# Joint relu and exp over the key and query banks, split statistics, and two-deep last groups in a fused attention and expert kernel

**Profiler page.** One profiled execution on the slowest core, in us unless ns is written; L12 is line 12 of the kernel. 1 busy time (PEld: TensorE's weight loads), 2 busy tenths in 40 slices (PEclk: granted clock), 3 DMA queues, 4 the chain that ended last, 5 costly groups with the idle time before them and its releaser, 6 DMA issues.

```text
span 896.7 us, 18991 instructions
## 1 busy us (share of the span) xinstructions
PE 766.1 (85%) x5580; PEld 714.9 (80%) x5581; DVE 436.7 (49%) x1145; ACT 365.6 (41%) x858; POOL 419.8 (47%) x484
## 2 busy tenths in 40 slices
PE   3878279888888877687599999999999999999992
PEld 2766268777677765566599999999999999999992
DVE  3567187878686877543233333333333333333430
ACT  3766265455645420100144434444443444344340
POOL 4237766473727256100036364555445364554644
PEclk7899698999999986766699999999999999999997
DMA  4436355455545343221789999999999999999973
GB/s 153 130 126 202 125 192 176 157 194 163 199 153 179 122 148 126 90 75 65 229 243 255 254 260 258 245 275 248 258 244 262 259 247 253 248 272 249 261 185 40
DMA packets 82113, 175.32 MB, mean 196 GB/s; under 512 B 10386, under 2 KB 42132, under 8 KB 82068
## 3 DMA queue, kind: packets, MB, share of 16 engines
q1 hardware_dynamic: 47700, 128.16, 44.0%
q0 software_dynamic: 27168, 37.70, 20.9%
q10 hardware_dynamic: 7200, 8.92, 3.6%
HBM read 120.28 MB, written 54.46 MB: 195 GB/s over the span
## 4 chain that ended last, share of the span: by engine, by line
PE 57%; DVE 11%; DMA 10%; ACT 8%; issue 6%; POOL 5%; SPq 1%; POOLq 1%; ACTq 0%; DVEq 0%
PE ps_y L1064 18%; PE ps_h L1064 17%; PE ps_o L1064 7%; DMA out<-ys,token_u 5%; DMA xg<-rows_by_expert 4%; PE ps_q L1064 4%; PE ps_x L1223 3%; POOL rows_by_expert L512 3%; ACT xa L575 3%; PE ps_o L1164 2%; PE ps_g L1105 2%; PE ps_k L1064 2%; DVE qs L878 2%; PE ps_t L1075 1%; ACT kf L592 1%
## 5 line engine op out<-in xcount | busy, mean ns | idle before, releaser
L546 POOL DMA_INDIRECT out<-ys,token_u x142 | 220.8, 1555 | 310.5 <-ACT ys L699 129.1
L1064 PE MATMUL ps_y<-w2s,hts 128*128 x1704 | 221.2, 285 | 0.0
L1064 PE MATMUL ps_h<-xgs,w1b 128*128 128x256 f32 x1704 | 214.4, 282 | 3.0 <-DVE xgs L1035 3.0
L1064 PEld LDWEIGHTS ps_h<-xgs,w1b 128*128 128x128 f32 x1704 | 207.6, 190 | 3.8 <-DVE xgs L1035 3.8
L1064 PEld LDWEIGHTS ps_y<-w2s,hts 128*128 128x128 f32 x1704 | 208.6, 188 | 0.0
L512 POOL DMA_INDIRECT rows_by_expert<-xa,slot_u x124 | 129.8, 1047 | 102.6 <-DVE slot_u L819 67.5
L1040 DVE SCALAR_TENSOR_TENSOR hts<-ps_h,hts 128x512 fp32r<-128x512 f32 x142 | 97.3, 686 | 118.7 <-ACT hts L693 118.5
L1064 PE MATMUL ps_k<-wkq,xns 128*128 128x264 f32 x384 | 69.1, 317 | 54.7 <-DVE kf L743 45.7
L699 ACT ACTIVATE ys<-ps_y,factor 128x256 f32<-128x256 f32 x142 | 59.6, 471 | 131.8 <-PE ps_y L1064 114.9
L1064 PEld LDWEIGHTS ps_k<-wkq,xns 128*128 128x128 f32 x384 | 55.3, 197 | 68.1 <-DVE kf L743 54.1
L693 ACT ACTIVATE hts<-ps_h 128x512 fp32r<-128x512 f32 x142 | 85.5, 602 | 43.7 <-PE ps_h L1064 43.7
(11 more groups left out here) (156 smaller groups left out, 809.3 us busy)
## 6 DMA issues: line engine op xcount, KB each, us to landing
w1b<-w_split SPq DMA_DIRECT2D x142, 512.0 KB, 5.3
xg<-rows_by_expert SPq DMA_DIRECT2D x71, 266.0 KB, 5.0
xt<-in_L_attn_x SPq DMA_DIRECT2D x16, 512.0 KB, 3.8
wraw<-in_L_ffn_W ACTq DMA_DIRECT2D x32, 256.0 KB, 3.3
w_split<-w1p SPq DMA_DIRECT2D x32, 256.0 KB, 3.9
xr<-in_L_attn_x SPq DMA_DIRECT2D x16, 512.0 KB, 4.3
out<-xr SPq DMA_DIRECT2D x16, 512.0 KB, 2.7
out<-ys,token_u POOLq DMA_INDIRECT x142
```

Of the source, the lines that this page charges most:

```text
L546: pool.indirect_dma_start(out_tokens, bass.IndirectOffsetOnAxis(ap=token_u[:, k, s:s + 1], axis=0), ys[:, k, s], None, compute_op=ALU.add) ...
L1064: ins = nc.tensor.matmul(out, stationary(s_), moving(m_), start=first and i == 0, stop=last and i == len(PASSES) - 1)
```

**Starting point.**

| what | value |
|---|---|
| time, median of 3 | 897.41 us |
| the profiled execution | 898.49 us, span 896.7 us |
| busy PE, DVE, ACT, POOL (whole span) | 766.1, 436.7, 365.6, 419.8 us |
| 100 to 300 us: busy PE, DVE, ACT | 164.7, 146.8, 110.4 us |
| 350 to 450 us: busy PE, DVE, ACT; granted clock | 71.5, 42.1, 11.0 us; 0.65 and 0.67 |
| 450 to 550 us: busy PE; granted clock | 99.5 us; 1.00 |

**Reference program.**

```python
xn = _layernorm(x, axis=-1)
q = jax.nn.elu(xn @ Wq.T + bq) + 1.0          # k the same with Wk, bk
v = xn @ Wv.T + bv
kv = jnp.einsum('bthd,bthe->bhde', k, v)
denom = jnp.einsum('bthd,bhd->bth', q, k.sum(axis=1))
num = jnp.einsum('bthd,bhde->bthe', q, kv)
attn = (num / jnp.clip(denom, 1e-06, None)[..., None]).reshape(B, T, C) @ Wo.T + bo
logits = xn @ Wg                               # softmax, top 2 of 8, normalized
h = jax.nn.relu(jnp.einsum('nd,edf->enf', xn, W1))
y = jnp.einsum('enf,efd->end', h, W2)
out = x + attn + jnp.einsum('ne,end->nd', combine, y)
```

**Change tried.**

- ScalarE takes keys and queries of a tile together, out of two neighbouring banks: relu(-z) of both, relu(z) of both, and exp of both; VectorE adds the two in one instruction out of SBUF, where it was one instruction for each out of the bank. TensorE takes the next tile when both relus have read the banks.
- VectorE makes mean and variance of a row with bn_aggr; GpSimd adds epsilon, negates the mean, and does the power and the shift.
- Group 6 may be normalized when the rows of group 0 have been sent, where it was all rows of groups 0 and 1. The second group of x is loaded from ScalarE's queue, and its statistics come before the projections' weights are made.
- From group 10 on queries are turned before the group before them is projected, with a second buffer for their parts. Input rows and results of the attention move in half groups through three buffers. The bias of the output is one matmul of 512 columns, where it was two of 256. Some steps change their slot.

```diff
-LAG = 3
+LAG = 2
 TOP = 8
 UT = 8
 XRING = 6
 QRING = 7
+KRING = 3
+XR = 3
+TAIL = 10
...
-        def attention(x, first):
-            g, t = (x - NT - first) // TILES, (x - NT - first) % TILES
-            return g if t == 0 and 0 <= g < GROUPS else None
+        WEIGH, SCALE, TURN, SPLIT, PROJECT, ADD = range(6)
+        STEADY = (7, 9, 11, 12, 13, 14)
+        LAST = (6, 9, 10, 11, 15, 16)
+
+        def attention(x, what, after=0):
+            for g in range(GROUPS):
+                if x == NT + TILES * g + (STEADY if g < TAIL else LAST)[what] + after:
+                    return g
+            return None
...
+        FIRST_SENDS = ORDER_ROWS + CHOICES * (TILES - SUB)
+
         def sends(w):
-            return ORDER_ROWS + CHOICES * (UT - SUB) if w == 0 else CHOICES * UT
+            return CHOICES * (UT - TILES) if w == 0 else CHOICES * UT
...
+        def unit_sent(eng, w):
+            if w == 0:
+                eng.wait_ge(first_sent, 16 * FIRST_SENDS)
+            eng.wait_ge(sent[w % 3], sent_through(w))
...
+        def key_row(i):
+            return kqf[:, i % KRING]
+
+        def key_and_query(i):
+            return kqf[:, i % KRING:query_slot(i) + 1:query_slot(i) - i % KRING, :]
+
+        def query_parts(g):
+            return qs_last if g > TAIL and (g - TAIL) % 2 else qs
...
-            load_x(1)
...
-            def load_xr(g):
-                if g < 2:
+            def load_xr(g, pair):
+                j = 2 * g + pair
+                if j < XR:
                     sp.wait_ge(proj_split, 1)
-                wait(sp, out_stored[g % 2], 16 * (g // 2))
-                sp.dma_start(xr[:, g % 2], x_rows[g]).then_inc(xr_in[g % 2], 16)
-
-            def store_out(g):
-                sp.wait_ge(o_added, 2 * (g + 1))
-                sp.dma_start(out_rows[g], xr[:, g % 2]).then_inc(out_stored[g % 2], 16)
+                wait(sp, out_stored[j % XR], 16 * (j // XR))
+                sp.dma_start(xr[:, j % XR], x_rows[g][:, 2 * pair:2 * pair + 2]).then_inc(xr_in[j % XR], 16)
+
+            def store_out(g, pair):
+                j = 2 * g + pair
+                sp.wait_ge(o_added, j + 1)
+                sp.dma_start(out_rows[g][:, 2 * pair:2 * pair + 2], xr[:, j % XR]).then_inc(out_stored[j % XR], 16)
...
-                mean, spread = stats[:, k, :, 1::3], stats[:, k, :, 2::3]
-                pool.wait_ge(stats_ready, TILES * (n + 1))
-                pool.tensor_tensor(msum[:, :], mean[:, :, 0], mean[:, :, 1], ALU.add).then_inc(m_step, 1)
-                pool.tensor_tensor(mdiff[:, :], mean[:, :, 0], mean[:, :, 1], ALU.subtract).then_inc(m_step, 1)
-                pool.tensor_tensor(qsum[:, :], spread[:, :, 0], spread[:, :, 1], ALU.add).then_inc(m_step, 1)
-                pool.wait_ge(m_step, M_STEPS * n + 2)
-                pool.tensor_scalar(mdiff[:, :], mdiff[:, :], 0.5, None, ALU.mult).then_inc(m_step, 1)
-                pool.wait_ge(m_step, M_STEPS * n + 3)
-                pool.tensor_scalar(qsum[:, :], qsum[:, :], 1.0 / C, EPS, ALU.mult, ALU.add).then_inc(m_step, 1)
-                pool.tensor_scalar(minus_mean[:, k], msum[:, :], -0.5, None, ALU.mult).then_inc(mean_ready, 1)
-                pool.wait_ge(m_step, M_STEPS * (n + 1))
-                pool.tensor_tensor(msq[:, :], mdiff[:, :], mdiff[:, :], ALU.mult).then_inc(squared, 1)
-                pool.wait_ge(squared, n + 1)
-                pool.tensor_tensor(var_eps[:, :], msq[:, :], qsum[:, :], ALU.add).then_inc(var_ready, 1)
+                pool.wait_ge(moments_ready, TILES * (n + 1))
+                wait(pool, rstd_ready, n)
+                pool.tensor_scalar(var_eps[:, :], moments[:, k, :, 1], EPS, None, ALU.add).then_inc(var_ready, 1)
+                wait(pool, shift_ready, n)
+                pool.tensor_scalar(minus_mean[:, :], moments[:, k, :, 0], -1.0, None, ALU.mult).then_inc(mean_ready, 1)
                 pool.wait_ge(var_ready, n + 1)
                 wait(pool, xn_ready, TILES * (n - 1))
                 pool.tensor_tensor(rstd[:, k], var_eps[:, :], minus_half[:, :], ALU.pow).then_inc(rstd_ready, 1)
                 pool.wait_ge(rstd_ready, n + 1)
                 pool.wait_ge(mean_ready, n + 1)
-                pool.tensor_tensor(shift[:, k], minus_mean[:, k], rstd[:, k], ALU.mult).then_inc(shift_ready, 1)
+                pool.tensor_tensor(shift[:, k], minus_mean[:, :], rstd[:, k], ALU.mult).then_inc(shift_ready, 1)
...
-                                            xa[:, (2 * w + t // TILES) % XRING, t % TILES, :], None).then_inc(sent[w % 3], 16)
+                                            xa[:, (2 * w + t // TILES) % XRING, t % TILES, :], None
+                                            ).then_inc(first_sent if w == 0 and t < TILES else sent[w % 3], 16)
...
+                    if n == XRING:
+                        act.wait_ge(first_sent, 16 * FIRST_SENDS)
+                    else:
+                        unit_sent(act, w)
...
-            def key(i):
-                act.wait_ge(zk_ready, i + 1)
-                wait(act, kx_used, i - TILES + 1)
-                nc.scalar.activation(kf[:, i % TILES], ps_k[:, 0:C], ACT.Relu, scale=-1.0).then_inc(kneg_ready, 1)
-
-            def key_exp(i):
-                act.wait_ge(kneg_ready, i + 1)
-                nc.scalar.activation(kf[:, i % TILES], kf[:, i % TILES], ACT.Exp, scale=-1.0).then_inc(kexp_ready, 1)
+            def signed_parts(i):
+                act.wait_ge(z_ready, i + 1)
+                wait(act, kx_used, i - KRING + 1)
+                if i % TILES == 0:
+                    wait(act, q_turned, HALVES * (i // TILES - QRING + 1))
+                nc.scalar.activation(key_and_query(i), ps_kq[:, :, 0:C], ACT.Relu, scale=-1.0).then_inc(negative_ready, 1)
+                wait(act, kq_ready, i - 1)
+                nc.scalar.activation(positive[:, i % 2], ps_kq[:, :, 0:C], ACT.Relu).then_inc(positive_ready, 1)
 
             def copy_logits(i):
                 w = i // UT
                 wait(act, top_at, UT * (w - 1))
                 nc.scalar.copy(logits[:, w % 2, i % UT], ps_k[:, C:KG]).then_inc(logits_copied, 1)
 
-            def query_relu(i):
-                act.wait_ge(zq_ready, i + 1)
-                if i % TILES == 0:
-                    wait(act, q_turned, HALVES * (i // TILES - QRING + 1))
-                nc.scalar.activation(query_row(i), ps_q[:, 0:C], ACT.Relu, scale=-1.0).then_inc(qneg_ready, 1)
-
-            def query_exp(i):
-                act.wait_ge(qneg_ready, i + 1)
-                nc.scalar.activation(query_row(i), query_row(i), ACT.Exp, scale=-1.0).then_inc(qexp_ready, 1)
+            def exponential(i):
+                act.wait_ge(negative_ready, i + 1)
+                nc.scalar.activation(key_and_query(i), key_and_query(i), ACT.Exp, scale=-1.0).then_inc(exp_ready, 1)
...
-                wait(act, o_ready, 2 * g)
+                wait(act, o_ready, 2 * (g if g <= TAIL else g - 1))
+                if g > TAIL:
+                    act.wait_ge(z_ready, TT)
                 for h in range(HALVES):
                     act.wait_ge(q_turned, HALVES * g + h + 1)
-                    nc.scalar.copy(qs[:, HI, h], ps_t[:, h, :]).then_inc(q_hi, 1)
+                    nc.scalar.copy(query_parts(g)[:, HI, h], ps_t[:, h, :]).then_inc(q_hi, 1)
...
+            act.dma_start(xt[:, 1], x_rows[1]).then_inc(x_in[1], 16)
...
+            def tile_moments(n):
+
+                dve.wait_ge(stats_ready, TILES * (n + 1))
+                wait(dve, var_ready, n - 1)
+                wait(dve, mean_ready, n - 1)
+                for t in range(TILES):
+                    nc.vector.bn_aggr(out=moments[:, n % 2, t, :], in_=stats[:, n % 2, t, :]).then_inc(moments_ready, 1)
...
+            def key_query(i):
+                dve.wait_ge(positive_ready, i + 1)
+                dve.wait_ge(exp_ready, i + 1)
+                nc.vector.tensor_tensor(key_and_query(i), key_and_query(i), positive[:, i % 2], ALU.add).then_inc(kq_ready, 1)
...
             tile_stats(0, range(TILES))
+            tile_moments(0)
+            tile_stats(1, range(TILES))
+            tile_moments(1)
...
-                if s is not None and v == 3:
-                    copy_sums(s)
-                g = attention(at, ADD)
-                if g is not None:
-                    add_attention(g, 0)
-                g = attention(at, ADD + 1)
-                if g is not None:
-                    add_attention(g, 1)
-                if w is not None and u == (3 if w < UNITS - 1 else 2):
-                    slots(w)
-                    if w == UNITS - 1:
-                        tables()
-                if w == UNITS - 1 and u == 0:
+                last_unit = w == UNITS - 1
+                if last_unit and u == 0:
                     top_values(w)
                     top_experts(w)
                     choose(w)
-                if s is not None and v == 7:
+                if w is not None and u == (1 if last_unit else 3):
```

(169 more changed lines are left out.)

65 lines of the change are left out of this document (33 added, 32 removed).

**Estimate beforehand.** The expert stage was taken as bound by TensorE and left alone; gains were sought in the 433 us ahead of it. 12 + 5 + 3 + 6 = 26 us gave about 871 us, range 848 to 890.

**Outcome.** Slower: a run takes 4.3% more time than it did.

The changed kernel took 934.95 us (median of 4, 932.05 to 942.16) where the kernel before took 897.7 us (median of 4, one run more than above): a ratio of 1.0426, with a 95% interval of 1.0374 to 1.0478. It is 37 us slower; the forecast was 871 us, and the range 848 to 890.

What follows compares the result with a forecast made beforehand.

Steps and rivals of the forecast that it cites:

- The expert stage is left alone: Expert stage: claimed to be bound by TensorE and untouched by the change; only the 433 us ahead of it count.
- The change takes VectorE out of the loop, 12 us gained in the tile loop: Tile loop: TensorE goes on after two relus, no longer waiting behind VectorE's other work; 10 us in 200, 12 over the loop.
- the stall on sent rows: Tile loop: one stall, about 15 of TensorE's 31.4 us waiting for VectorE's kf, set apart before taking two thirds.
- 5 us from the rows' landing: Normalizing of group 6: waits for GpSimd's deviation and shift instead of unit 0's last row at 104.9 us; 5 us earlier.
- 3 us from the earlier second group: Start of the kernel: the earlier second group gives some 3 us.
- 6 us in the last groups: Last groups, TensorE idle 24.7 us: one gap less by turning ahead, and merged bias matmuls, give 6 us; a gap stays.
- 20 us or more: Last groups: the gain if TensorE came back to its full clock there, instead of the 6 us.
- ScalarE sets the pace, 908 us: Wider relus and last copies: TensorE waits 0.3 us more in 64 slots, half-clock last groups lose the start's gain; slower 0.09.

**Why the prediction was wrong.**

**The main cause.** The change put one VectorE step, the low part of the expert weights, behind the sum of keys and queries and behind three statistics. ScalarE issues the load that overwrites the raw weights, and stands there until that step is done, before it goes on to the work that frees the banks for TensorE. Moved back ahead of the sum, this step alone takes the changed kernel from 934.95 to 875.07 us, faster than the 898.7 us of the kernel before in the same runs. With VectorE's order kept and only the load issued one slot later, where ScalarE does not stand, the changed kernel takes 888.31 us. The changed order of VectorE, put into the kernel before, takes it to 935.8 us, and with the load issued one slot later as well it is back at 898.03 us. With the step between the sum and the statistics the changed kernel takes 916.83 us. Five kernels agree; the cause is shown. Some 13 us, the difference between 875.07 and 888.31, hang on where the step stands on VectorE itself, and the reason of these is open.

**"The expert stage is left alone": right.** From the last add of the attention to the end it took 471.3 us before and 468.7 us after.

**"The change takes VectorE out of the loop, 12 us gained in the tile loop": this is the step that failed.** It followed the one hand-over that the rows of before show, from ScalarE's exp over VectorE's key to TensorE, and took it for the only one. The diff reorders VectorE's steps too, and another engine waits for each of them. The low part of the weights had a ScalarE wait behind it of 13.1 us in the kernel before; in the changed kernel it was 54.0 us, with TensorE waiting 78.4 us ahead of the tiles. The tile loop took 377.4 us where the forecast had it some 20 us shorter than the 324.3 us of before. The wait is no wait of a computation: ScalarE issues a transfer, and what the issue waits for holds up whatever stands behind it on ScalarE. The Trainium skill (PSUM — Partial Sum Buffer, Engine vs sequencer instructions) calls the queues of ScalarE and VectorE strictly first in, first out. The trace of the changed kernel agrees: the step's end at 229.12 us, the load at 229.15 and the normalizing at 229.66, though nothing but the order of the program ties the last two.

**The size of the gain there was wrong as well.** With the step moved back, from group 5 on (the first is group 0) the tile loop takes 219.6 us (first logits of group 5 at 100.9, last at 320.5) where before it took 216.6 us (107.7 to 324.3): no gain from taking VectorE out of TensorE's loop, where 12 us were forecast. TensorE's waits ahead of the tiles are 42.2 us with it and 45.7 us before. The 12 us did not follow from the reading either: with the stall on sent rows (15.8 us) taken off, two thirds of TensorE's wait for the key is about 10 us from 100 to 300 us, but 20 us over the whole loop (45.7 less 15.8, times two thirds).

**"5 us from the rows' landing and 3 us from the earlier second group": about right, but hidden.** The forecast was that group 6 would no longer wait for the last sent rows but for GpSimd's shift. So it is with the step moved back, where the normalizing starts at 96.9 us instead of 104.9:

```profile
96.93 1.09 ACT L599 ACTIVATE xa<-xt,shift,rstd 128x256 f32<-128x256 f32 x2 [6.32 <-POOL shift L467]
```

The same step in the kernel before:

```profile
104.93 2.08 ACT L575 ACTIVATE xa<-xt,shift,rstd 128x256 f32<-128x256 f32 x4 [14.67 <-DMA rows_by_expert<-xa,slot_u]
```

The first logits of group 5 come at 100.9 us instead of 107.7, 6.8 us earlier against 8 forecast; the first tile of all is 3.2 us earlier. In the changed kernel they come at 120.3 us, since the stands begin with the first tiles.

**"6 us in the last groups": right in size for the changed kernel (101.2 to 94.5 us), and the gap came as reasoned.** TensorE idles 2.80 us before each turn (the transposing of a group's queries), while VectorE adds (0.69), clips (0.18), inverts (0.55) and scales (1.23). TensorE's records of the changed kernel there:

```profile
430.90 1.97 PE L1177 MATMUL ps_t<-ident,kqf 128*128 128x128 f32 x8 [2.80 <-DVE kqf L895]
...
437.09 2.93 PE L1090 MATMUL ps_kq<-ms,qs 128*128 128x256 f32 x12
442.82 1.97 PE L1177 MATMUL ps_t<-ident,kqf 128*128 128x128 f32 x8 [2.80 <-DVE kqf L895]
```

And two turns of the kernel with the step moved back:

```profile
370.80 1.09 PE L1177 MATMUL ps_t<-ident,kqf 128*128 128x128 f32 x8 [2.80 <-DVE kqf L895]
...
374.27 1.68 PE L1090 MATMUL ps_kq<-ms,qs 128*128 128x256 f32 x12
378.75 1.09 PE L1177 MATMUL ps_t<-ident,kqf 128*128 128x128 f32 x8 [2.80 <-DVE kqf L895]
```

The gap is the same, but a group takes 11.9 us at half clock in the one and 8.0 us at full clock in the other. The last groups took 83.2 us there, 18 us less than before: near the "20 us or more" that the prediction named for the case that TensorE came back to its full clock, and left out of its sum. Over all of the last groups the granted clock was 0.67 before, 0.60 in the changed kernel and 0.76 there. Most of the 23 us by which that kernel beats the one before are these. So its 875.07 us lie near the forecast of 871 by luck: nothing came in the tile loop where 12 us were forecast, and 18 us in the last groups where 6 were. What decides on the clock here, with the same instructions and the same gaps, stays open; no run isolated it.

**The rival, "ScalarE sets the pace, 908 us", had the side and the engine right, and the reason wrong.** It is not wider relus that hold TensorE up: with all of them in place the kernel takes 875.07 us. ScalarE was busy 177.2 of the 356 us from 20 us to the end of the loop; it was waiting. Nor does the rival's sum give 908: 0.3 us in each of 64 slots is 19 us, and if the last groups lose what the start gives, that makes 917 us.

**What to carry to other kernels.**

When a diff reorders the steps of an engine, list for each moved step who waits for it, transfers too, and ask what stands behind that wait in the waiter's program: a load that waits for a buffer holds up all the computation behind it. Issue such a load where its wait has long been met. In a profile, an idle time whose releaser has nothing to do with the instruction behind it points to an issue in between, and its length before and after a change is the first thing to compare.

**What the runs showed of the hardware that was not expected.**

- A stand of ScalarE cost about its own length. Around the 30 loads ScalarE was idle 75.3 us in the changed kernel, 62.0 us with the step ahead of the statistics and 2.3 us with it ahead of the sum: 13 us less came with 18 us less of time, 73 us less came with 60.
- Part of what a stand costs is TensorE's clock. The 12 matmuls of a tile took 2.94 us at a granted clock of 0.50 after TensorE had been idle for 4.97 us, and 1.78 us at 1.00 for the next tile, which it reached without an idle time. In the loop the granted clock was 0.85 against 0.92 with the step moved back, and TensorE was busy 261.6 us against 239.6.
- The same instructions of the last groups ran at both levels of the clock, with the same gap of 2.80 us: 11.9 us a group at a granted clock of 0.50, and 8.0 us at 1.00.
- ScalarE's relu over both banks (512 columns) takes 0.60 us, where one of 256 columns takes 0.38 us. The records of neighbouring instructions overlap: the next one starts 0.49 us after the wide relu and 0.28 us after a narrow one, so joining two saves 0.07 us.
